# One masked 128-lane product in place of four 32-lane copies, in a DLRM tower with a cross network

## The edit

For each half the four copies, one for each token of a step on its own 32 lanes, become one product on all 128 lanes. It writes all four columns of each field: `x`, broadcast over the columns, times the `ONE` field of step 0 of `diag`, which holds 1 in a lane's own column and 0 in the other three. The other work and its order stay. The semaphore's count of a half falls from G + 1 = 5 to 2 ahead of the products of pairs.

```diff
-        HALF_STEPS = G + 1 + NB_ + NA + PIECES
+        HALF_STEPS = 1 + 1 + NB_ + NA + PIECES
...
                     wait_for(dve, triples_done, i * (2 * BANKS_PER_BLOCK) + 2 * BANKS_PER_HALF * (half - 1))
-                    for g in range(G):
-                        lanes = slice(EMB * g, EMB * (g + 1))
-                        nc.vector.tensor_copy(diag[half % 2][lanes, :, 0:FIELDS, g], x[lanes]).then_inc(half_ready, 1)
+                    own_token = diag[half % 2][:, 0, ONE, :]
+                    nc.vector.tensor_tensor(
+                        diag[half % 2][:, :, 0:FIELDS, :], x.unsqueeze(3).broadcast_to([P, HALF, FIELDS, G]),
+                        own_token.unsqueeze(1).unsqueeze(1).broadcast_to([P, HALF, FIELDS, G]),
+                        ALU.mult).then_inc(half_ready, 1)
```

## The program it belongs to

```python
e = jnp.stack([tbl_0[ids[:, 0]], ..., tbl_25[ids[:, 25]]], axis=1)     # 2048 x 26 x 32
x1 = jnp.einsum('bik,bjk,hij->bhk', e, e, W1) + b1[None, :, None]
x2 = jnp.einsum('bik,bjk,hij->bhk', x1, e, W2) + b2[None, :, None]
z = jnp.sum(jnp.concatenate([x1, x2], axis=1), axis=-1)
h = jnp.concatenate([z, dense_ctx], axis=1)
h = jnp.maximum(h @ W_top1 + b_top1, 0.0)
h = jnp.maximum(h @ W_top2 + b_top2, 0.0)
y = h @ W_top3
```

## Where the time went without the edit

| | before |
|---|---|
| time, median of 3 runs | 486.83 us (483.85 to 487.43) |
| the profiled execution's own time | 482.63 us |
| its span | 480.9 us |
| TensorE matmul busy | 441.2 us (92%) |
| VectorE busy | 376.2 us (78%) |
| GpSimd busy | 334.6 us (70%) |
| ScalarE busy | 190.0 us (40%) |
| mean granted TensorE clock | 0.979 |
| GpSimd gather instruction, shortest / median / longest | 940 / 947 / 2582 ns |
| four copies into `diag` (128 instructions) | 71.7 us busy |

### Profiler output for the unedited kernel

One profiled execution on the slowest core, in us unless ns is written; L12 is line 12 of the kernel. 1 busy time (PEld: TensorE's weight loads), 2 busy tenths in 40 slices (PEclk: granted clock), 3 DMA queues, 4 the chain that ended last, 5 costly groups with the idle time before them and its releaser, 6 DMA issues.

```text
span 480.9 us, 16953 instructions
## 1 busy us (share of the span) xinstructions
PE 441.2 (92%) x6768; PEld 411.9 (86%) x6768; DVE 376.2 (78%) x1325; ACT 190.0 (40%) x521; POOL 334.6 (70%) x328
## 2 busy tenths in 40 slices
PE   2993778898999999999999999999999999998996
PEld 1553777897999999999999999989899999997895
DVE  6989999969979889695959697896969696937600
ACT  7649432422525252525252524333252524242422
POOL 6877777777777777777777777777777777871000
PEclk9996879998999999999999999999999999999999
DMA  7611020012121202020111111111102020100000
GB/s 262 212 24 46 15 60 13 15 25 52 21 58 21 57 14 59 12 60 13 43 31 27 47 27 47 24 49 22 52 18 56 13 61 12 29 14 20 3 8 0
DMA packets 22049, 19.74 MB, mean 41 GB/s; under 512 B 7080, under 2 KB 18800, under 8 KB 22016
## 3 DMA queue, kind: packets, MB, share of 16 engines
q1 hardware_dynamic: 11776, 14.04, 9.1%
q0 software_dynamic: 10240, 5.26, 6.7%
HBM read 16.23 MB, written 0.01 MB: 34 GB/s over the span
## 4 chain that ended last, share of the span: by engine, by line
POOL 69%; issue 20%; PE 7%; DVE 2%; DMA 1%; ACT 0%; POOLq 0%; DVEq 0%
POOL rows L403 69%; PE acc_first L787 1%; PE acc_z L814 1%; PE acc_mlp L874 1%; PE acc_second L797 1%; PE acc_mlp L865 1%; DMA ids_all<-in_ids 1%; DMA rows<-in_tbl,ids_all 0%; PE acc_z L831 0%; DVE diag L634 0%; DVE pairs L637 0%; DVE raw L616 0%; PE acc_mlp L866 0%; PE acc_z L823 0%; DVE pairs L653 0%
## 5 line engine op out<-in xcount | busy, mean ns | idle before, releaser
L403 POOL DMA_INDIRECT rows<-in_tbl,ids_all x320 | 333.7, 1043 | 99.2 <-issue 97.2
L787 PE MATMUL acc_first<-diag,pairs 128*63 128x108 f32 (+1 forms) x2048 | 132.0, 265 | 16.8 <-DVE pairs L653 15.7
L787 PEld LDWEIGHTS acc_first<-diag,pairs 128*63 128x63 f32 (+1 forms) x2048 | 104.9, 139 | 25.8 <-issue 12.2
L814 PE MATMUL acc_z<-trip,weights 127*128 127x128 f32 x832 | 101.2, 276 | 1.0 <-ACT weights L983 0.6
L1024 ACT COPY trip<-acc_first 127x432 f32<-127x432 f32 x128 | 66.4, 519 | 80.5 <-PE acc_first L787 79.5
L814 PEld LDWEIGHTS acc_z<-trip,weights 127*128 127x128 f32 x832 | 96.4, 192 | 1.3 <-ACT weights L983 0.8
L797 PE MATMUL acc_second<-diag,pairs 128*64 128x40 f32 (+1 forms) x2048 | 85.9, 218 | 0.0
L797 PEld LDWEIGHTS acc_second<-diag,pairs 128*64 128x64 f32 (+1 forms) x2048 | 82.3, 125 | 0.0
L634 DVE COPY diag<-raw 32x416 f32<-32x416 f32 x128 | 71.7, 560 | 3.4 <-DVE raw L616 0.2
L616 DVE STREAM_TRANSPOSE raw<-rows 128x832 f32<-128x832 f32 x16 | 28.7, 1793 | 57.4 <-DMA rows<-in_tbl,ids_all 57.2
L637 DVE TENSOR_TENSOR pairs<-raw 128x288 f32<-128x288 f32 (+8 forms) x288 | 71.3, 319 | 0.0
(11 more groups left out here) (102 smaller groups left out, 409.0 us busy)
## 6 DMA issues: line engine op xcount, KB each, us to landing
ids_int<-in_ids_small SPq DMA_DIRECT2D x17, 384.0 KB
rows<-in_tbl,ids_all POOLq DMA_INDIRECT x320
gram<-trip SPq DMA_DIRECT2D x112, 8.5 KB
trip<-trip SPq DMA_DIRECT2D x90, 18.0 KB
weights<-in_L_rec_W SPq DMA_DIRECT2D x2, 512.0 KB, 9.3
top<-in_W_top SPq DMA_DIRECT2D x2, 512.0 KB, 9.4
pairs<-in_rows_small SPq DMA_DIRECT2D x1, 800.0 KB, 7.8
trip<-trip SPq DMA_DIRECT2D x32, 8.5 KB
```

The costliest lines, as they stand in the source:

```text
L403: nc.gpsimd.indirect_dma_start(out=rows[t % 2][:, EMB * f:EMB * (f + 1)], out_offset=None, in_=tables[f], in_offset=bass.IndirectOffsetOnA ...
L787: ins = nc.tensor.matmul(acc_first[n % 2][lo:hi, FIELDS1 * G * x:FIELDS1 * G * (x + 1)], pairs[half % 2][:, t, lo:hi], diag[half % 2][:, t ...
L814: nc.tensor.matmul(acc_z[:, cols], weights1[0:FIRST, j, :], trip1[0:FIRST, j, cols], start=(j == 0), stop=False)
```

## On the chip

The kernel now needs 7.0% more time.

The changed kernel takes 520.5 us in the median (518.0 to 521.5, 4 runs), against 486.4 us for the kernel before (483.9 to 487.4, 4 runs): 1.070 times, 95% interval 1.065 to 1.076. The forecast was 486.3 us, range 483.3 to 489.3.

The account below looks back on a forecast made before the run. GpSimd's gather instructions were taken to bound the kernel, with VectorE's work between tiles covered by slack. Only the last tile's gain counted: 486.8 - 0.5 = 486.3 us, range 483.3 to 489.3.

Parts of the forecast that it names:

- GpSimd's gathers set the end: Whole kernel: the chain of waits lies on GpSimd's gather instructions for 69% of the span and their issue for 20%.
- VectorE would gain: Each half: one product replaces four copies of 566 ns, saving VectorE about 0.5 us a half, 15 us over 32 halves.
- the estimate for the product: The new 128x1664 product: 205 + 1632 x 0.94 = 1.74 us, scaled from products of 288 and 32 elements; taken as 1.8.
- The 15 us of elapsed time forecast over 32 halves: VectorE's gain over all halves, nearly all of which was to turn into longer waiting for the gather.
- the last tile would gain 0.5 us: Last tile: TensorE starts its half 0.5 us sooner, then runs almost without a gap to the end.
- covered by slack: Between two tiles: VectorE waits about 4 us a tile for gathered rows, so only its last tile's work counts in full.
- The prediction's slower case: Under the products: some 46 gathers stretched by 0.1 us each, 5 us more, 491.5 us; chance 0.06 of over 1% slower.

## Looking back

### Why the prediction was wrong

The main cause: the product that replaced the copies, a `tensor_tensor` of VectorE with two inputs in SBUF (the on-chip memory of the lanes), shuts a gather instruction of GpSimd out until it ends. The kernel is bound by these gathers. 28 of them ended 0.81 to 0.82 us after the end of a product, and the 320 together took 34.3 us more (368.0 against 333.7 us), where the kernel's median rose by 34.1 us. With a one-input reduction of nearly the same length (1.87 us) on the same 128 lanes, which writes the same cells but leaves out the mask, the kernel took 480.4 us, less than with the copies (484.3 us in the same set of runs).

- That GpSimd's gathers set the end, 69% of the chain and 20% in their issue, was right, and is still so after (71% and 19%). This is also why the error was costly.
- That VectorE would gain was right: the estimate for the product was 1.74 us and I took 1.8; it took 1.88. Filling `diag` went from 71.7 to 60.2 us of busy time. The 15 us of elapsed time forecast over 32 halves turned into VectorE's waiting for rows, and the slower gathers added to it: 7.3 us a tile against 4.3.
- That the last tile would gain 0.5 us was right for VectorE (9.39 to 8.86 us up to TensorE's first matmul) and wrong for the end: TensorE had been idle for 6.19 us, its next 4 us had a mean granted clock of 0.60 (between the levels of 1.2 and 2.4 GHz), and its part after that took 37.1 us against 35.7. Net, the tail is 0.9 us longer.
- The step that failed is the one that took VectorE's work between two tiles to be "covered by slack". It is covered as to VectorE's own time, but it acts on the engine that has none. The prediction's slower case named the way, a product that stretches the gathers beneath it, but sized it at the mean excess of 0.1 us for each of 46 gathers, 5 us, with a chance of 0.06. That was the step's price, and it was the wrong number: 0.1 us is the mean over all 320 gathers, and nearly all of the two-input products behind it took 0.2 to 0.45 us each. The hold lasts until the instruction's end, so it grows with its length: 32.6 us over 28 gathers, 1.16 us each.
- It could have been read from the kernel before. Of the 135 gathers that had a two-input product running 0.12 us after their start, 124 lasted over 0.96 us; of the other 185 only 23 did. Of these 147, 108 ended 0.81 to 0.83 us after the end of a two-input product; under the 16 transposes, just as long as the new product (1.79 us), 26 gathers took 0.95 us in the mean. The longest gather of all, 2.58 us, lay under a two-input subtraction about as long as the new product, at the start of the kernel (it ended 1.14 us after the subtraction, under the cast behind it). An average gather period is 0.94 + 0.30 us of issue. A product of 1.88 us is longer than that, so it always catches one, and from a random point of the period it holds it for 1.88 - 1.24 / 2 = 1.26 us in the mean; times 30 products that run beside gathers, an estimate of 38 us. Measured were 32.6 us for 28 of them, and 34.3 us net for all gathers.
- Part of the loss is not the product's length but the copies' absence. With the whole product in the second half of the first tile alone, and copies in the other 31 halves, the kernel took 491.7 us against 484.3 before: one gather was shut out for 14.87 us by a run of two-input products that the copies used to interrupt. In the changed kernel the two gathers of this kind last 6.63 and 5.13 us, 9.9 us above 0.94 us each.
- Cut into four products of 416 elements the same work took 493.8 us against 484.3 before, and two such long gathers (8.40 and 5.23 us) account for all that was left of the loss; with the copies put back in the three tiles where no one-hot masks (for the lookups in the small tables) are made between the products, it took 484.9 us against 484.3 before, which is no difference.

The longest gather of the kernel before, from its timeline:

```profile
17.59 1.83 DVE L539 TENSOR_TENSOR pairs<-pairs,small_parts 125x1600 f32<-125x1600 f32 x1
17.98 2.58 POOL L403 DMA_INDIRECT rows<-in_tbl,ids_all  x1 [0.30 <-issue]
```

What stays open: whether the second input or the opcode decides, since every two-input instruction here is a `tensor_tensor` and no one-input instruction is; why some one-input instructions held a gather in the kernel before (a cast of 0.97 us held one for 0.63 us until its own end, and eight gathers under the 32-lane copies lasted 1.15 to 1.18 us), while the reductions and transposes did not; and what exactly lets a gather in between two products, since the 0.28 us copy of 272 elements did not, while the 0.55 us copies on 32 lanes did. None of this was tried. The rule of the Trainium skill ("SBUF — State Buffer", "Who interferes with whom") puts it on two SBUF inputs, with the port pair that VectorE and GpSimd share as an exclusive lock; the 28 holds agree, and a hold of 14.87 us over more than 60 instructions shows that GpSimd is not always served at the end of the first.

### What to carry to other kernels

- Where GpSimd issues indirect DMAs and sets the pace, price a VectorE instruction by what it does to them as well: a product with two inputs in SBUF held a gather for 1.16 us in the mean of its 1.88, although VectorE was idle a fifth of the time. Merging four copies into this product saved VectorE 0.45 us a half (2.33 to 1.88 us from start to end, in the mean of the halves) and cost the gathers 1.1 us.
- In the timeline, subtract the end of each VectorE instruction from the ends of the long gathers. A constant (here 0.82 us) names the holder, and instructions of another kind with the same length (here the transposes) are the control.
- Do not let two-input products follow each other in long runs: the masks and the four 32-lane copies between them kept the longest gather at 2.58 us, a single 0.28 us copy did not. Or use a form that holds nothing, as the reduction here. A slack engine's instruction count is not a cost, its hold on the critical engine is.

### What the runs showed of the hardware

- A gather instruction of GpSimd (940 to 947 ns when undisturbed) is stopped about 0.12 us after its start and resumes when the product ends: in all six traces most of the long ones end 0.81 to 0.83 us after a two-input product, whatever the product's length from 0.2 to 1.88 us. The rest, 39 of 147 in the kernel before, do not keep that distance. VectorE is not slowed in turn: the product took 1875 to 1901 ns in all 32 cases.
- Two inputs are not the only way: in the kernel before a one-input cast of 0.97 us held a gather for 0.63 us (it ended 0.82 us after the cast), and eight gathers under a one-input copy on 32 lanes took 1.15 to 1.18 us.
- One gather can be kept out for 14.87 us by two-input instructions in a row. Consecutive ones mostly start 0.07 to 0.10 us before the one ahead has ended (4 pieces of 583 ns take 2.09 us), while the copies on 32 lanes leave some 0.03 us between one's end and the next one's start (the trace's starts and lengths in the kernel before).
- A one-input reduction of 1,664 elements takes 1.87 us, the two-input product of as many 1.88 us: as good as the same for VectorE, while the gathers beneath them take 944 and 1991 ns in the mean.
